# Expert blocks of two tiles with single tiles behind them, and attention and feed-forward in one program

**Profile.** One profiled execution on the slowest core, in us unless ns is written; L12 is line 12 of the kernel. 1 busy time (PEld: TensorE's weight loads), 2 busy tenths in 40 slices (PEclk: granted clock), 3 DMA queues, 4 the chain that ended last, 5 costly groups with the idle time before them and its releaser, 6 DMA issues. The chain is left out here.

```text
span 2057.4 us, 33918 instructions
## 1 busy us (share of the span) xinstructions
PE 1826.3 (89%) x11480; PEld 1537.6 (75%) x11480; DVE 1429.9 (70%) x3030; ACT 879.9 (43%) x1425; POOL 1228.4 (60%) x860
## 2 busy tenths in 40 slices
PE   5999999998389999999999998588888885799997
PEld 4778877777389999999999998465555554566665
DVE  4677666766356666666666664577999995688885
ACT  4232233231155666656666664233444433344443
POOL 2335444454567778777778775761444443488886
PEclk9999999999599999999999999799999997899999
DMA  2001101000656665565655663320000000000000
GB/s 87 11 21 42 42 31 32 32 22 34 194 209 207 201 208 194 194 209 194 214 192 194 206 198 113 96 72 0 0 1 1 1 0 0 0 11 21 10 21 21
DMA packets 58901, 181.83 MB, mean 88 GB/s; under 512 B 6471, under 2 KB 36167, under 8 KB 43847
## 3 DMA queue, kind: packets, MB, share of 16 engines
q1 hardware_dynamic: 42070, 153.84, 22.5%
q0 software_dynamic: 6144, 16.79, 2.6%
q10 hardware_dynamic: 10608, 10.23, 1.4%
HBM read 155.66 MB, written 25.17 MB: 88 GB/s over the span
## 5 line engine op out<-in xcount | busy, mean ns | idle before, releaser
L1327 POOL TENSOR_TENSOR up_lo<-up_raw,up_hi 128x1024 fp32r<-128x1024 f32 x156 | 373.7, 2408 | 52.7 <-ACT up_hi L1177 51.0
L1334 POOL TENSOR_TENSOR down_lo<-down_raw,down_hi 128x2048 fp32r<-128x2048 f32 x39 | 180.9, 4639 | 126.8 <-ACT down_hi L1195 126.8
L1289 DVE SCALAR_TENSOR_TENSOR silu<-tanh,gate_ps 128x512 f32<-128x512 f32 x156 | 107.3, 688 | 204.7 <-ACT tanh L1203 204.7
L1136 PE MATMUL up_ps<-x_hi,up_hi 128*128 128x256 f32 x624 | 185.6, 297 | 9.4 <-DVE h_lo L1242 7.2
L1136 PE MATMUL gate_ps<-x_hi,up_hi 128*128 128x256 f32 x624 | 177.4, 284 | 6.4 <-issue 6.4
L1177 ACT CAST up_hi<-up_raw 128x1024 fp32r<-128x1024 f32 x156 | 165.1, 1059 | 40.4 <-DMA up_raw<-in_gupT 40.4
L1154 PE MATMUL y_ps<-down_hi,h_hi 128*128 128x256 f32 x624 | 180.4, 289 | 0.0
L1139 PE MATMUL up_ps<-x_hi,up_lo 128*128 128x256 f32 x624 | 177.3, 284 | 0.0
L1138 PE MATMUL up_ps<-x_lo,up_hi 128*128 128x256 f32 x624 | 177.2, 284 | 0.0
L1138 PE MATMUL gate_ps<-x_lo,up_hi 128*128 128x256 f32 x624 | 177.2, 284 | 0.0
L1156 PE MATMUL y_ps<-down_lo,h_hi 128*128 128x256 f32 x624 | 177.0, 284 | 0.0
(11 more groups left out here) (328 smaller groups left out, 5263.5 us busy)
## 6 DMA issues: line engine op xcount, KB each, us to landing
up_raw<-in_gupT SPq DMA_DIRECT2D x78, 1024.0 KB, 5.4
down_raw<-in_downT SPq DMA_DIRECT2D x39, 1024.0 KB, 4.8
xs<-dispatch SPq DMA_DIRECT2D x39, 256.0 KB, 2.7
expert_out<-y_out ACTq DMA_DIRECT2D x39, 256.0 KB, 4.8
xT<-in_xT SPq DMA_DIRECT2D x8, 512.0 KB, 3.4
xin<-in_x SPq DMA_DIRECT2D x8, 512.0 KB, 3.8
out<-rows SPq DMA_DIRECT2D x8, 512.0 KB, 2.9
dispatch<-zero_rows SPq DMA_DIRECT2D x9, 256.0 KB, 2.0
```

Source lines behind the costliest of these rows:

```text
L1136: nc.tensor.matmul(out, up_hi[:, m, cols], x_hi[:, d, :], start=(d == 0), stop=False)
L1289: nc.vector.scalar_tensor_tensor(out=silu[:, n % 2, :], in0=tanh[:, n % 2, :], scalar=1.0, in1=gate_ps[n % 2][:, :], op0=ALU.add, op1=ALU. ...
L1327: nc.gpsimd.tensor_tensor(up_lo[:, tiles, :], up_raw[:, n * G * PIECE:(n + 1) * G * PIECE].rearrange("p (m n) -> p m n", m=G), up_hi[:, ti ...
L1334: nc.gpsimd.tensor_tensor(down_lo[:, :, :], down_raw[:, :].rearrange("p (m n) -> p m n", m=NMF), down_hi[:, :, :].bitcast(F32), ALU.subtra ...
```

**Timings so far.**

| what | value |
|---|---|
| median of 3 runs | 2058.48 us (2057.01 to 2063.15) |
| the profiled execution | 2059.27 us |
| its span | 2057.4 us |
| TensorE matmul busy | 1826.3 us (89%) |
| VectorE busy | 1429.9 us (70%) |
| GpSimd busy | 1228.4 us (60%) |
| ScalarE busy | 879.9 us (43%) |
| mean granted TensorE clock | 0.964 |

**Computes.**

```python
x = _layernorm(x + _L0_attn_ref(x, ...))
x = _layernorm(x + _L0_ffn_ref(x, gate_w, gate_up_proj, down_proj))   # 8 experts of width 1024, top 2
x = _layernorm(x + _L1_attn_ref(x, ...))                              # top 32 of 1024 scores
x = _layernorm(x + _L1_ffn_ref(x, w_gate, w_up, w_down))              # fp4_linear three times
# an expert:  g, u = split(x @ gup.T);  acc += ce * (silu(g) * u @ dn.T)
# attention:  keep the top 32 of q @ k.T, divide by their sum, times v
```

**Modification.** A slot is now a pair of tiles or a single tile: 31 pairs of 256 rows and 9 singles of 128 rows replace the 39 blocks. Singles come behind the pairs; they are not split, but multiplied in plain fp32 with their own code on each engine, and their weights go through three buffers, two of which lie where the pairs kept the split weights. The plan of blocks finds for each expert how many pairs and singles it has. The row numbers of the tokens are corrected at the start of the expert stage instead of at the end of the plan. Of the FP4 rounding of the third weight, half now lies beside the singles. Sparse attention and feed-forward become one stage: the weights are turned in attention's slots 6 to 17, the first two feed-forward tiles are rounded in the last slot, and the last attention tile is finished between the first feed-forward tiles. Scores have three buffers instead of four, and the mask and the kept scores are written in place. The feed-forward's loop is written out.

```diff
-NBLK = (2 * B * SEQ + NE * (BLK - 1)) // BLK
+
+
+NSUB = (2 * B * SEQ + NE * (P - 1)) // P
+NS = NE + (NSUB - NE) % 2
+NBLK = (NSUB - NS) // 2
+NSLOT = NBLK + NS
...
+        with ExitStack() as halves:
+            def half(name, shape):
+                return halves.enter_context(nc.sbuf_tensor(name, shape, F32R))
+
+            up_hi, up_lo = half("up_hi", [P, NMF, PIECE]), half("up_lo", [P, NMF, PIECE])
+            down_hi, down_lo = half("down_hi", [P, NMF, DM]), half("down_lo", [P, NMF, DM])
+            x_hi, h_hi = half("x_hi", [P, KD, BLK]), half("h_hi", [P, NMF, BLK])
+
+        up_one, up_two = sb("up_one", [P, NMF * PIECE]), sb("up_two", [P, NMF * PIECE])
+        down_one, down_two = sb("down_one", [P, NMF * DM]), sb("down_two", [P, NMF * DM])
...
+                def load_single(s):
+                    k = s % 3
+                    row = sp.value_load(g.blk_row[0:1, NBLK + s:NBLK + s + 1], min_val=0, max_val=NE * STR)
+                    sp.wait_ge(turned, TURNS + max(s * 2 - 2, 0))
+                    sp.dma_start(xs[:, s % 2, :], g.dispatch[bass.ds(row, P), :]).then_inc(xs1_in[s % 2], 16)
+                    weight = sp.value_load(g.blk_weight[0:1, NBLK + s:NBLK + s + 1], min_val=0, max_val=(NE - 1) * P)
+                    for half in range(2):
+                        if s == 0:
+                            sp.wait_ge(up_lo_done, GROUPS - NG + (half + 1) * NG // 2)
+                        elif s < 3:
+                            sp.wait_ge(up_full, GROUPS - NG + (half + 1) * NG // 2)
+                        else:
+                            sp.wait_ge(up_full, GROUPS + s * 2 - 6 + half + 1)
+                        tiles, cols = slice(half * HALF_M, (half + 1) * HALF_M), HALF_M * PIECE
+                        sp.dma_start(ups[k][:, tiles, :],
+                                     g.gupT[bass.ds(weight, P), half * cols:(half + 1) * cols].rearrange(
+                                         "p (m n) -> p m n", m=HALF_M)).then_inc(up1_in[k][half], 16)
+                    if s == 0:
+                        sp.wait_ge(down_lo_done, NBLK)
+                    else:
+                        sp.wait_ge(y_full, OUTS + max(s - 2, 0))
+                    sp.dma_start(downs[k], g.downT[bass.ds(weight, P), :].rearrange("p (m n) -> p m n", m=NMF)
+                                 ).then_inc(down1_in[k], 16)
+
+                for s in range(NS):
+                    load_single(s)
...
+                def turn_single(s):
+                    pe.wait_ge(xs1_in[s % 2], (0 if s % 2 else LOADS) + s // 2 * 16 + 16)
+                    if s:
+                        pe.wait_ge(x1_kept, s * 2)
+                    else:
+                        pe.wait_ge(x_lo_done, TURNS)
+                    for d in range(KD):
+                        nc.tensor.transpose(turn_ps[d][:, 0:P], xs[:, s % 2, d * P:(d + 1) * P],
+                                            g.ident[:, :]).then_inc(turned, 1)
+
+                def up_single(s):
+                    pe.wait_ge(x1_kept, s * 2 + 2)
+                    for half in range(2):
+                        if s % 3 == 0:
+                            pe.wait_ge(up1_in[0][half], LOADS + s // 3 * 16 + 16)
+                        elif half == 0:
+                            pe.wait_ge(up1_in[s % 3][half], s // 3 * 32 + 32)
+                        for k, (ps, full) in enumerate(((gate_ps, gate_full), (up_ps, up_full))):
+                            if k == 0:
+                                pe.wait_ge(gate_free, GROUPS + 2 + (s * 2 - 2 + half + 1 if s else 0))
+                            elif s:
+                                pe.wait_ge(h1_done, s * 2 - 2 + half + 1)
+                            else:
+                                pe.wait_ge(h_lo_done, GROUPS)
+                            for j in range(HALF_M):
+                                m = half * HALF_M + j
+                                for d in range(KD):
+                                    mm = nc.tensor.matmul(ps[half][:, j * P:(j + 1) * P],
+                                                          ups[s % 3][:, m, (d * 2 + k) * P:(d * 2 + k + 1) * P],
+                                                          xT1[s % 2][:, d, :], start=(d == 0), stop=(d == KD - 1))
+                            mm.then_inc(full, 1)
+
+                def down_single(s):
+                    pe.wait_ge(down1_in[s % 3], (0 if s % 3 else LOADS) + s // 3 * 16 + 16)
+                    pe.wait_ge(y_free, OUTS + max(s - 1, 0))
+                    for m in range(NMF):
+                        if m % HALF_M == 0:
+                            pe.wait_ge(h1_done, s * 2 + m // HALF_M + 1)
+                        mm = nc.tensor.matmul(y_ps[s % 2][:, 0:DM], h1[s % 2][:, m, :], downs[s % 3][:, m, :],
+                                              start=(m == 0), stop=(m == NMF - 1))
+                    mm.then_inc(y_full, 1)
...
+                for s in range(NS):
+                    up_single(s)
+                    if s + 1 < NS:
+                        turn_single(s + 1)
+                    down_single(s)
...
+                def keep_x(s):
+                    act.wait_ge(up_full, GROUPS + max(s * 2 - 2, 0))
+                    for d in range(KD):
+                        act.wait_ge(turned, TURNS + s * 2 + d + 1)
+                        nc.scalar.copy(xT1[s % 2][:, d, :], turn_ps[d][:, 0:P]).then_inc(x1_kept, 1)
+
+                def single(s):
+                    for half in range(2):
+                        act.wait_ge(gate_full, GROUPS + s * 2 + half + 1)
+                        act.wait_ge(gate_free, GROUPS + 2 + (s * 2 - 2 + half + 1 if s else 0))
+                        nc.scalar.activation(tanh[:, half, :], gate_ps[half][:, :], ACT.Tanh,
+                                             scale=0.5).then_inc(tanh_done, 1)
+                    if s + 1 < NS:
+                        keep_x(s + 1)
+                    act.wait_ge(stored, LOADS)
+                    if s >= 2:
+                        act.wait_ge(stored1[s % 2], (0 if s % 2 else LOADS) + s // 2 * 16)
+                    act.wait_ge(y_full, OUTS + s + 1)
+                    nc.scalar.copy(y_out[:, s % 2, :], y_ps[s % 2][:, 0:DM]).then_inc(y_free, 1)
+                    act.wait_ge(y_free, OUTS + s + 1)
+                    row = NBLK * BLK + s * P
+                    act.dma_start(g.expert_out[row:row + P, :], y_out[:, s % 2, :]).then_inc(stored1[s % 2], 16)
...
+                def single(s):
+                    for half in range(2):
+                        dve.wait_ge(tanh_done, GROUPS + s * 2 + half + 1)
+                        if s:
+                            dve.wait_ge(h1_done, s * 2 - 2 + half + 1)
+                        nc.vector.scalar_tensor_tensor(out=silu[:, half, :], in0=tanh[:, half, :], scalar=1.0,
+                                                       in1=gate_ps[half][:, :], op0=ALU.add,
+                                                       op1=ALU.mult).then_inc(gate_free, 1)
+                        dve.wait_ge(up_full, GROUPS + s * 2 + half + 1)
+                        dve.wait_ge(gate_free, GROUPS + 2 + s * 2 + half + 1)
+                        dve.wait_ge(y_full, OUTS + max(s - 1, 0))
+                        nc.vector.scalar_tensor_tensor(out=h1[s % 2][:, half * HALF_M:(half + 1) * HALF_M, :],
+                                                       in0=by_tile(silu[:, half, :]), scalar=0.5,
+                                                       in1=by_tile(up_ps[half][:, :]), op0=ALU.mult,
+                                                       op1=ALU.mult).then_inc(h1_done, 1)
...
+                    is_expert, of_expert = (a[:, 0:2 * NT * NE].rearrange("p (a e) -> p a e", e=NE) for a in (wa, wm))
+                    chained(nc.vector.tensor_tensor(is_expert, g.expert_of[:, :].unsqueeze(2).to_broadcast([P, 2 * NT, NE]),
+                                                    g.iota8[:, :].unsqueeze(1).to_broadcast([P, 2 * NT, NE]),
+                                                    ALU.is_equal))
+                    for k, table in enumerate((g.held_rows, g.single_move, g.pair_shift)):
+                        chained(nc.vector.tensor_tensor(of_expert, is_expert,
+                                                        table[:, :].unsqueeze(1).to_broadcast([P, 2 * NT, NE]), ALU.mult))
+                        chained(nc.vector.tensor_reduce(moved[:, k, :], of_expert, AX.X, ALU.add))
+                    chained(nc.vector.tensor_tensor(moved[:, 0, :], g.slot_of[:, :], moved[:, 0, :], ALU.is_ge))
+                    chained(nc.vector.tensor_tensor(moved[:, 1, :], moved[:, 1, :], moved[:, 0, :], ALU.mult))
+                    chained(nc.vector.tensor_tensor(moved[:, 2, :], moved[:, 2, :], moved[:, 1, :], ALU.add))
+                    chained(nc.vector.tensor_tensor(g.slot_of[:, :], g.slot_of[:, :], moved[:, 2, :], ALU.subtract))
...
+                for i in range(6 * PARTS, NBLK):
```

(258 more changed lines are left out.)

545 lines of the change are left out of this document (219 added, 326 removed).

**Predicted.** The prediction took TensorE to bound the expert stage and feed-forward, VectorE attention. It summed 2058.5 - 146 (pairs) + 121 (singles) - 24 (seam) + 3 (attention) = 2012 us, range 1990 to 2036 us.

**Outcome.** The kernel now needs 3.9% less time.

The changed kernel takes 1980.3 us (median of 4, 1978.6 to 1981.18), the kernel before 2060.28 us in the same comparison: a ratio of 0.9611, 95% interval 0.9593 to 0.9629. The prediction of 2012 us had the sign right and missed the size: 80 us came off, not 46. The profiled execution has a span of 1979.3 us, for 2057.4 us before.

The account below looks back on a forecast made before the run.

Parts of the forecast that it names:

- the sign: Whole kernel: faster by over 0.3%, chance 0.88; within 0.3%, 0.05; slower, 0.07.
- Eight pairs fewer, 146 us: Expert stage: at 18.3 us a pair of tiles on TensorE, eight pairs fewer take 146 us away.
- Nine singles at 13.5 us, 121 us: Expert stage: nine unsplit plain fp32 tiles come in at 13.5 us each on TensorE, adding 121 us.
- The loads of the singles' weights nearly hide: Expert stage: a single's 3.1 MB of weights need about 10 us to load, nearly hidden behind its work.
- The seam, 30 us earlier and 6.5 us given back: Attention to feed-forward: gate product starts 30 us earlier; about 6.5 us of last-tile work moves into feed-forward; 24 us stay.
- Attention 3 us slower: Attention, still bound by VectorE: twelve weight turns and one buffer fewer cost perhaps 3 us.
- the slower kernel that the forecast thought possible: Singles take 20 us each (34 us lost), 30 attention slots grow 1 us each: about 2098 us; chance of slower 0.07.
- The search for rows hides behind the first weights: Before the expert stage's first products: the new search for rows hides behind the first weights' loading, with no term in the sum.

**Why the sign was right and the size wrong.**

The main cause of the measured gain is that TensorE computes fewer tiles in the expert stage: 71 of 128 rows in place of 78. With the expert part of the change alone the kernel took 2010.9 us for 2061.2 us, 50 of the 80 us. The second cause is the seam between attention and feed-forward: with that part alone it took 2031.6 us, 30 us. The sum that was forecast had both, and was short by 32 us in four terms.

**Eight pairs fewer, 146 us: right.** The pairs took 18.3 us each before and after; their end came 146 us earlier, counted from their start.

**Nine singles at 13.5 us, 121 us: this step failed.** They take 10.82 us each, 97.4 us in all, and that is 24 of the 32 us that were missed. The forecast took 0.15 us for a short fp32 record, between 0.17 and 0.12 us, by dividing the busy time of groups of linear attention by their records. The measured price is 0.111 us. The timeline of TensorE before, in linear attention, shows what was wrong with the division: the records of 128x130, 0.17 us by the quotient, come in runs of two or four, and each run ends with a last record's full latency.

```profile
407.18 0.67 PE L588 MATMUL st<-vaug,k_dec 128*128 128x130 f32 x4
...
411.77 0.44 PE L588 MATMUL st<-vaug,k_dec 128*128 128x130 f32 x2
```

Two records more take 0.67 - 0.44 = 0.23 us, 0.115 us each; the 0.17 us of the quotient is this plus a share of the tail. In a single the 64 short records follow one another and the tail counts once. Nor was the price a matter of columns: with only 64 of 128 columns in the up products, 16 records still took 1.79 us and the kernel 1981.0 us for 1980.3 us, where a price by streamed columns alone would have halved. The records of eight columns in the kernel before had shown the same, 16 in a run of 1.70 us, 0.106 us each:

```profile
421.71 1.85 PE L514 MATMUL pj<-gate_wT,x1T 128*128 128x8 f32 x16
423.41 0.63 PE L536 MATMUL tr<-ident,qk 128*128 128x128 f32 x4
```

The Trainium skill (TensorE: Matmul & The Clock Gate, section LDWEIGHTS) puts the time of loading the stationary operand at its columns over 1.2 in nanoseconds, whatever its rows; for 128 columns that is an estimate of 107 ns. The spacing of 0.111 us agrees with it for operands of 128 rows; 16 records with operands of 64 rows, by turns in the two halves of the partitions, stood 0.068 us apart, and no run here shows whether they were loaded at the same time. So the price is measured, and its cause is not shown.

**The loads of the singles' weights nearly hide: right.** TensorE was busy for 20.00 of 20 us in every such stretch of the singles, with the DMA engines at a share of 1.01 in the first. The margin was thinner than forecast: the forecast set 10 us of loading against 13.5 us of work for each single, and the work took 10.82 us. The loads also ran faster, at 417 GB/s at first and not at the 337 GB/s that the forecast scaled from 202 GB/s at a share of 60%.

**Fewer tiles, not better ones.** A single is dearer than half a pair: 10.82 us for 9.14 us. Seven tiles fewer are worth 7 x 9.14 = 64 us, and nine singles at 1.68 us over half a pair take 15 us back: 49 us, as the traces show from the first pair product to the last copy of y (675.5 us for 724.4 us). With one pair traded for two singles, still 71 tiles, the kernel took 1984.4 us for 1980.3 us, and that last copy came 2.8 us later.

**The seam, 30 us earlier and 6.5 us given back: the first part right, the second mis-sized.** From the first search of the last tile to the first gate product it was 54.2 us and is 22.0 us, 32.2 us less. The last tile's turning and weighing do run inside the feed-forward, for 5.1 us (1689.11 to 1694.16), but the stretch from the first gate product to the end grew by 0.9 us only. The old start had its own loss, which the forecast left out: its first gate product took 5.06 us at a granted clock of 0.50, and takes 2.63 us at 1.00 now. TensorE also waited for VectorE between the first tiles, where the last tile's work now lies: the third gate product started 14.8 us after the first and starts 14.9 us after it. From the seventh gate product to the last, both kernels take 8.59 us a tile. About half of the gain of the seam is that the weights are turned earlier: with the turns put back into the seam, and x rounded only behind them, the kernel took 2002.5 us, 22 us more, 15 us of it the turns themselves and the rest the rounding of x and a slower first product. Nearly all of the other half is the drain of the last tile: before, the turns started 14.7 us after the weighing of the last tile but one had ended (1730.59 to 1745.27), and now the first gate product itself starts 0.8 us after it (1683.22 to 1684.05).

**Attention 3 us slower: wrong, it stayed the same.** The 3 us were a guess without a row. From the first score to the first search of the last tile it is 305.6 us in both kernels. VectorE bounds this stretch (200.00 of 200 us busy after), and neither the twelve turns on TensorE nor the wait of ScalarE's copies for the in-place selection reached it. So the slower kernel that the forecast thought possible, with attention slots longer by 1 us, did not come about.

**The search for rows hides behind the first weights: right.** The first pair product stands at 555.0 us for 554.9 us.

**Not in the forecast:** the combine stage is 2.1 us longer (126.0 us for 123.9 us). It is so with the expert part alone too (126.3 us) and not with the seam alone, and the granted clock in it is 0.84 for 0.88. Why the clock is lower there after singles stays open.

By these terms, 24 us from the singles, 7 us from the seam (31 us for 24 us) and 3 us from attention, less 2 us in the combine stage, the 32 us are accounted for. The singles, the seam and attention were all forecast too slow.

**What to carry to other kernels.**

Where work is padded to a fixed tile, count the tiles that are computed and multiply by the price of one; a smaller tile that is dearer per row still wins if it takes enough padding away. The price of a short instruction is read from start to start in a long run, or from the difference of two runs of different length, and not from busy time divided by count, which adds the tail of every short run. Between two stages, look for what the second stage prepares from data known long before, and put it into a stretch that another engine bounds: it cost nothing there and 15 us in the seam.

**What the runs showed of the hardware.**

- An fp32 record with a 128x128 stationary operand took 0.111 us with 128 and with 64 streamed columns and 0.106 us with 8, at a granted clock of 1.00; with 256 columns it took about 0.22 us (3.46 us from 1140.42 to the next record at 1143.88, over 16). With operands of 64 rows, by turns in the two halves of the partitions, 16 records of 128 columns took 0.068 us each.
- Loads of weights reached 417 GB/s over 20 us beside a TensorE that was never idle.
- The feed-forward as a loop and as 32 written-out rounds ran at the same pace: from the seventh to the last gate product 214.84 us before and 214.83 us after, 8.59 us a tile.
